# Moving the end columns of the last stage to ScalarE, adding products of the identity on an idle TensorE, and reordering a stack load in a four-stage image kernel

## What was changed

In the last stage ScalarE multiplies the end columns, in place of GpSimd, at three places of its program, and GpSimd issues half of the shifted copies. Products of the identity (fp16, 128x256, results never read) are added to TensorE at five places of attention and the deformable stage. SyncE loads stack 0 before it stores the maps of tile 2. ScalarE evacuates the maps of tile 3 before the first relus, and rounds the corners of tile 1 before the maps of tile 2. One semaphore is merged into another, with its counts adjusted.

```diff
 # attention, GpSimd, VectorE and TensorE: wide_ready is merged into rel_ready
-            pool.wait_ge(wide_ready, 2)
+            pool.wait_ge(rel_ready, 2)
...
-                    pe.wait_ge(rel_ready, 4)
+                    pe.wait_ge(rel_ready, 6)
 # attention, TensorE
             norm.gather(pe)
+            keep_busy(nc, ov[1], ident, 20)
             pe.wait_ge(scaled, 1)
...
                     project_values(g)
+            keep_busy(nc, ov[1], ident, 56)
             for w in range(-AHEAD, NWIN + 1):
...
                     scores(w + 2, 1)
+
+            pe.wait_ge(exp_done, 8 * NWIN)
+            keep_busy(nc, sc[1][:, 0, :], ident, 20)
 # deformable stage, SyncE
             load_patch(0)
+            load_stack(sp, 0)
             store_maps(2)
-            load_stack(sp, 0)
             load_stack(sp, 1)
 # deformable stage, TensorE
             norm.gather(pe)
+            keep_busy(nc, ops, ident, 30)
             pe.wait_ge(pads_done, 3)
...
             spread(0)
+            keep_busy(nc, ops, ident, 6)
             for t in range(DTILES):
 # deformable stage, ScalarE
+            high(1)
             bias_maps(2)
-            high(1)
+            bias_maps(3)
             for b in (2, 3):
                 relu(0, b)
 
-            biased, highs, prepared = {(0, 0): 3}, {(0, 5): 2}, {(0, part): (2, part) for part in range(4)}
+            biased, highs, prepared = {}, {(0, 5): 2}, {(0, part): (2, part) for part in range(4)}
 # last stage
+        def shift(eng, i, quarters, done):
+
+            first, end = runs[i]
+            eng.wait_ge(xn_ready, pieces_until[i])
+            for b in quarters:
+                run = xn[C * b:C * b + C, first:end]
+                copies = bass.AP(run.tensor, run.offset, [run.ap[0], [1, 3], [1, end - first]])
+                eng.dma_start(xs[0:3 * C, b, :, :].rearrange("p r c -> p (r c)")[:, first:end], copies).then_inc(done[i], 16)
 # last stage, SyncE
-            for i, (first, end) in enumerate(runs):
-                sp.wait_ge(xn_ready, pieces_until[i])
-                for b in range(NB):
-                    ...
+            for i in range(len(HCHUNKS)):
+                shift(sp, i, range(NB // 2), shifted)
 # last stage, ScalarE
+            def ends(i):
+
+                act.wait_ge(shifted[i], 16 * (NB // 2))
+                act.wait_ge(shifted_rest[i], 16 * (NB // 2))
+                r0, r1 = HCHUNKS[i]
+                for side, (a, b) in enumerate(((r0, r1), (max(r0 - 1, 0), r1 if r1 == HR else r1 - 1))):
+                    columns = xs[0:3 * C, :, a:b, (W - 1) * side]
+                    nc.scalar.activation(columns, columns, ACT.Copy, scale=inner[:, side:side + 1]).then_inc(xs_ready, 1)
...
-            for u in range(len(units)):
+            for u in range(4):
+                hidden(u)
+            ends(0)
+            for u in range(4, len(units)):
                 hidden(u)
             take(0)
+            ends(1)
             take(1)
             spectra(0)
+            ends(2)
 # last stage, GpSimd
-            for i, ((first, end), (r0, r1)) in enumerate(zip(runs, HCHUNKS)):
-                pool.wait_ge(shifted[i], 16 * NB)
-                for side, (a, b) in enumerate(((r0, r1), (max(r0 - 1, 0), r1 if r1 == HR else r1 - 1))):
-                    ends = xs[0:3 * C, :, a:b, (W - 1) * side]
-                    nc.gpsimd.tensor_scalar(ends, ends, inner[:, side:side + 1], None, ALU.mult).then_inc(xs_ready, 1)
+            pool.wait_ge(padded, 4)
+            for i in range(len(HCHUNKS)):
+                shift(pool, i, range(NB // 2, NB), shifted_rest)
```

More of the change, by code:

```diff
@@ L210, in stage_attention @@
         normed, pt_ready, even_ready, odd_ready = sem("normed"), sem("pt_ready"), sem("even_ready"), sem("odd_ready")
-        pv_done, wide_ready, masked, res_step = sem("pv_done"), sem("wide_ready"), [sem("masked0"), sem("masked1")], sem("res_step")
+        pv_done, masked, res_step = sem("pv_done"), [sem("masked0"), sem("masked1")], sem("res_step")
         v_loaded = [sem(f"v_loaded{i}") for i in range(VSRING)]
@@ L375, in _ @@
             for b in range(2):
-                nc.vector.tensor_copy(hm_wide[:, b, :, :], hm[:, :].unsqueeze(2).broadcast_to([P, HEADS, Q64])).then_inc(wide_ready, 1)
+                nc.vector.tensor_copy(hm_wide[:, b, :, :], hm[:, :].unsqueeze(2).broadcast_to([P, HEADS, Q64])).then_inc(rel_ready, 1)
             nc.vector.tensor_scalar(relhw[:, :, :], relc[:, :].unsqueeze(2).broadcast_to([P, WIN, WIN]),
                                     half[:, 0:1], None, ALU.mult).then_inc(rel_ready, 1)
-            dve.wait_ge(rel_ready, 1)
+            dve.wait_ge(rel_ready, 3)
             nc.vector.scalar_tensor_tensor(relhw[:, :, :], relc[:, :].unsqueeze(1).broadcast_to([P, WIN, WIN]),
@@ L386, in _ @@
                 if y == 0:
-                    dve.wait_ge(rel_ready, 2)
+                    dve.wait_ge(rel_ready, 4)
                     nc.vector.tensor_copy(rel_pairs[:, :, :], relhw[:, :, :]).then_inc(rel_ready, 1)
-                    dve.wait_ge(rel_ready, 3)
+                    dve.wait_ge(rel_ready, 5)
                     nc.vector.tensor_tensor(rel_pairs[2 * C:P, :, :], relhw[2 * C:P, :, :], rel_pairs[2 * C:P, :, :], ALU.subtract).then_inc(rel_ready, 1)
@@ L393, in _ @@
                     rest_queries(2 * y + h)
-            dve.wait_ge(wide_ready, 2)
+            dve.wait_ge(rel_ready, 2)
             for w in range(-AHEAD, NWIN + 1):
@@ L1849, in stage_fftconv @@
         prod = [sb(f"prod{i}", [P, 2, NB, HID]) for i in range(2)]
-        shifted, xs_ready = [ctx.enter_context(nc.semaphore(f"fc_shifted{i}")) for i in range(len(HCHUNKS))], ctx.enter_context(nc.semaphore("fc_xs_ready"))
+        shifted, shifted_rest = ([ctx.enter_context(nc.semaphore(f"fc_{n}{i}")) for i in range(len(HCHUNKS))] for n in ("shifted", "shifted_rest"))
+        xs_ready = ctx.enter_context(nc.semaphore("fc_xs_ready"))
         runs = [(W * r0 - (r0 > 0), W * r1 - (r1 < HR)) for r0, r1 in HCHUNKS]
@@ L1882, in _ @@
             sp.wait_ge(padded, 4)
-            for i, (first, end) in enumerate(runs):
-                sp.wait_ge(xn_ready, pieces_until[i])
-                for b in range(NB):
-                    run = xn[C * b:C * b + C, first:end]
-                    copies = bass.AP(run.tensor, run.offset, [run.ap[0], [1, 3], [1, end - first]])
-                    sp.dma_start(xs[0:3 * C, b, :, :].rearrange("p r c -> p (r c)")[:, first:end], copies).then_inc(shifted[i], 16)
+            for i in range(len(HCHUNKS)):
+                shift(sp, i, range(NB // 2), shifted)
             for n, (j0, j1) in enumerate(MERGES):
```

## The program it belongs to

```python
def reference(x, ...):                  # x: 4 images, 32 channels, 96 x 96
    x = x + halo_attention(_gn(x), ...) # blocks of 8x8 queries, windows of 14x14 keys, 4 heads, relative positions
    x = x + deform_conv(_gn(x), ...)    # 3x3 offsets and sigmoid masks, four-corner sampling, contraction
    x = x + fourier(_gn(x), ...)        # rfft2, spectral weights, irfft2, plus a small dense correction
    x = x + fft_conv(_gn(x), ...)       # below
    return x

def _L3_conv_ref(x, w_hidden, b_hidden, w_dw, b_dw, w_out, b_out):
    hidden = _conv(x, w_hidden) + b_hidden[None, :, None, None]
    dw = _conv(hidden, w_dw, groups=w_dw.shape[0], padding='SAME') + b_dw[None, :, None, None]
    q, k, v = jnp.split(dw, 3, axis=1)
    ...                                 # 8x8 patches of q and k
    out = jnp.fft.irfft2(q_fft * k_fft, s=(PS, PS))
    ...
    output = v * out
    return _conv(output, w_out) + b_out[None, :, None, None]
```

## Baseline

| what | value |
|---|---|
| median of 3 runs | 494.52 us (493.69 to 497.04) |
| the profiled execution | 493.33 us; span of its slowest core 491.4 us |
| spans of the 8 cores | 482.1 to 491.4 us |
| busy: TensorE, VectorE, ScalarE, GpSimd | 410.7 (84%), 350.8 (71%), 286.1 (58%), 206.9 (42%) us |
| attention's windows | about 42 to 226 us |
| deformable stage | about 228 to 376 us, its 48 steps from 273 us |
| last stage | about 423 us to the end |
| mean granted TensorE clock | 0.941 of full speed on the slowest core |

### One profiled run, no edit

How to read it: one execution, slowest core, us unless ns; L and a number is a source line. 1 busy time by engine, 2 the same in 40 slices (tenths; PEclk the granted TensorE clock), 3 DMA queues, 4 the chain that set the end, 5 groups by cost and what they waited for, 6 DMA issues and landing times. The chain is left out here.

```text
span 491.4 us, 14280 instructions; the slowest of 8 cores (482.1 to 491.4 us)
## 1 busy us (share of the span) xinstructions
PE 410.7 (84%) x5593; PEld 278.5 (57%) x5593; DVE 350.8 (71%) x766; ACT 286.1 (58%) x894; POOL 206.9 (42%) x175
## 2 busy tenths in 40 slices
PE   0574997999999999984999698989888398788997
PEld 0253774776777767762333253555555296357885
DVE  2734995999999999986143475879998162873885
ACT  1263995998999989983172577588553112241322
POOL 0005985888898989872005351543400000051000
PEclk9995998999999999998799799999999788897999
DMA  5096784022143311002534856297451220060000
GB/s 136 30 193 150 172 221 112 27 73 71 61 143 119 120 42 34 28 10 50 127 110 102 176 180 160 78 165 154 116 81 35 54 65 3 5 165 1 2 17 32
DMA packets 39415, 44.46 MB, mean 90 GB/s; under 512 B 11632, under 2 KB 34169, under 8 KB 38969
## 3 DMA queue, kind: packets, MB, share of 16 engines
q1 hardware_dynamic: 35788, 36.39, 30.8%
q0 software_dynamic: 2304, 6.43, 4.8%
q10 hardware_dynamic: 1248, 0.64, 0.5%
HBM read 28.87 MB, written 12.51 MB: 84 GB/s over the span
## 5 line engine op out<-in xcount | busy, mean ns | idle before, releaser
L451 ACT ACTIVATE at_probs<-at_sc,at_nmx 128x196 f32<-128x196 f32 x288 | 120.8, 432 | 22.1 <-DVE at_nmx L333 21.7
L302 POOL TENSOR_TENSOR at_probs<-at_probs,at_rs 128x784 f32<-128x784 f32 x72 | 113.7, 1579 | 26.7 <-DVE at_rs L338 26.7
L530 PE MATMUL at_pt<-ident,at_probs 128*98 128x128 f32 x576 | 78.4, 280 | 6.9 <-DVE at_pts L343 4.0
L530 PEld LDWEIGHTS at_pt<-ident,at_probs 128*98 128x98 f32 x576 | 61.1, 130 | 29.0 <-issue 25.6
L333 DVE TENSOR_REDUCE at_nmx<-at_sc 128x4 f32<-128x784 f32 x72 | 69.2, 962 | 3.4 <-PE at_sc L518 3.3
L1027 ACT ACTIVATE dn_mix<-dn_mps 128x432 f32<-128x432 f32 x96 | 46.4, 531 | 42.5 <-PE dn_mps L886 42.3
L517 PE MATMUL at_sc<-at_k_pairs,at_qw 128*128 128x196 f16 x288 | 57.7, 258 | 9.8 <-DVE at_qw L231 7.9
L451 ACT ACTIVATION_READ_ACCUMULATOR at_probs<-at_sc,at_nmx 128x1 f32 x288 | 60.6, 210 | 0.0
L231 POOL TENSOR_TENSOR at_qw<-at_q_pairs,at_hm_wide 128x512 f16<-128x512 f16 x36 | 41.7, 1162 | 40.3 <-DMA at_q_pairs<-attention_queries 39.9
L518 PE MATMUL at_sc<-at_rel_pairs,at_qw 128*128 128x196 f16 x288 | 57.1, 253 | 0.0
L1125 DVE TENSOR_SCALAR dn_mix<-dn_mps 128x432 f32<-128x432 f32 x96 | 53.3, 596 | 3.1 <-PE dn_mps L886 3.0
(11 more groups left out here) (212 smaller groups left out, 616.0 us busy)
## 6 DMA issues: line engine op xcount, KB each, us to landing
fw_memory<-in_spectral SPq DMA_DIRECT2D x8, 512.0 KB, 3.7
at_vs<-attention_values SPq DMA_DIRECT2D x72, 49.0 KB
deform_corners<-dn_split POOLq DMA_DIRECT2D x10, 243.0 KB, 4.0
at_q_pairs<-attention_queries SPq DMA_DIRECT2D x12, 192.0 KB, 7.2
dn_patch<-deform_pixels SPq DMA_DIRECT2D x6, 384.0 KB
dn_offs<-deform_maps POOLq DMA_DIRECT2D x4, 486.0 KB, 7.1
dn_stack<-deform_corners SPq DMA_DIRECT2D x8, 216.0 KB
attention_values<-at_vrow SPq DMA_DIRECT2D x6, 256.0 KB, 8.2
```

What stands on the lines that cost most here:

```text
L302: nc.gpsimd.tensor_tensor(probs[s][p][:, :, :, :], probs[s][p][:, :, :, :], rs[s][:, 2 * p:2 * p + 2, :].unsqueeze(3).broadcast_to([P, 2, ...
L451: nc.scalar.activation(probs[s][p][:, b, j, :], sc[p][:, b, NK * j:NK * j + NK], ACT.Exp, bias=nmx[s][:, 2 * p + b, j:j + 1], accum_out=su ...
L530: mm = nc.tensor.transpose(pt[b % 2][0:HK, o:o + P], probs[s][p][:, b % 2, j, HK * c:HK * c + HK], ident)
```

## On the chip

The edit saved 1.3% of the run time.

| | before | changed |
|---|---|---|
| median, six runs of each | 494.75 us (492.26 to 498.34) | 488.31 us (486.31 to 494.97) |
| ratio to before | | 0.9873, interval 0.983 to 0.9916 |
| span of the slowest core in the profile | 491.4 us | 485.1 us |
| mean granted TensorE clock, 8 cores | 0.936 to 0.951 | 0.954 to 0.968 |

The change saves 6.4 us, 1.3%. Ratios, and all times and mean spans from here on, leave out executions in a slower state of the chip (over 1.5% above the fastest of their kernel, or with one die over 1% longer at a lower granted clock). In a later series the same pair gave 493.2 and 488.3 us, ratio 0.9922 (0.9883 to 0.996).

A forecast was written before the change was run, and what follows sets the result against it. At each place touched, TensorE was taken to be idle or at a low clock after idling. Terms of 5.2, 2.5, 1.5 and 3 us sum to 12.2, less 1.2 for cores not limited there: 483.5 us, range 479 to 489.

The forecast's parts named there:

- Last stage: Third projection behind GpSimd's end columns: 2.1 us of wait, 2.8 us of slow products, 0.3 from two queues, 5.2 us saved.
- two queues: Last stage: sharing the shifted copies between two queues was counted as 0.3 us saved.
- Entry of the deformable stage: 234 to 240 us, TensorE busy at clock 0.59: added products keep the clock up, first maps come sooner, 2.5 us saved.
- Stack 0: Deformable stage: load issued ahead of tile 2's stores lands before TensorE asks, ending a 3.3 us wait; 3 us counted.
- up to 2 more at the higher clock: Deformable stage, stack 0: up to 2 us beyond the 3.3 us wait, as the clock fell in that wait.
- Attention: First windows ran at clock 0.50, sharing the path with maxima and exponentials: 1.5 us saved; products at its own entry nothing.
- The other side: Last stage: GpSimd's copies land late, ScalarE stands, added products overrun idle time at low clock: 497 us; slower by over 1%: 0.02.

## Afterwards

### Why the prediction was right in its direction and in half of its sum

The forecast was 483.5 us, 11 us faster; 488.31 us was measured, 6.4 us faster, inside the range of 479 to 489 by 0.7 us. The largest part of the measured gain comes from the last stage, which takes 62.2 us in place of 66.5 in the mean of the cores; its part of the change alone gave a ratio of 0.9924, 3.8 us, and a mean span of the cores 2.9 us shorter. Most of what was gained early in the deformable stage was given back at one wait, and that is why the rest is small.

**Last stage: right, a little too large.** The prediction counted 2.1 us of wait, 2.8 us of slow products and 0.3 us from two queues, 5.2 us. On the slowest core before, TensorE waited 2.08 us for the end columns and then ran 24 products in 5.49 us at a clock of 0.50; after, they follow at once in 2.88 us. The mean gain is 4.3 us because not every core had the whole loss: seven had the wait, three of them ran the 24 products in 5.49 us, three in 4.33 to 4.58 and one in 2.94. Core 3 of the kernel before had neither the wait nor the slow products, and took 62.2 us for the stage already then. Its timeline:

```profile
439.49 4.13 POOL L1944 TENSOR_SCALAR fc_xs<-fc_xs,fc_inner 96x20 f32<-96x20 f32 x4 [2.71 <-DMA fc_xs<-fc_xn]
442.45 1.09 PE L2045 MATMUL fc_fps<-fc_qk,fc_dft 64*64 64x256 f32 x16
443.47 2.94 PE L2025 MATMUL fc_qps<-fc_wk,fc_xs 99*128 99x128 f32 x24
```

GpSimd's four multiplications took 4.13 us there and 7.30 us on the slowest core. Two queues gave nothing, where 0.3 us was counted: the first end columns were multiplied 10.5 us after the stage's entry before and 10.6 us after, in the mean of the cores. The Trainium skill, "DMA: Bandwidth & Descriptors", section "Issuing engines are not separate DMA queues", says that issuing from several engines saves only the time to initiate; the trace doesn't show even that as a gain. A term that the prediction lacked made up for it: the two multiplications before the first projection take 0.55 us on ScalarE, where GpSimd took 1.24 to 1.31 us on seven cores, and TensorE begins its first projection 0.5 us sooner.

**Entry of the deformable stage: right where it acts, and partly lost later.** The prediction had 2.5 us for keeping the clock up. The first maps came 2.5 us earlier in the mean of the cores (14.5 us after the stage's entry before, 12.0 us after), since the granted clock went from 0.59 to 1.00 between 234 and 240 us; without the added products they came at 14.2 us. Without them the changed kernel's stage was 1.1 to 2.3 us longer and the mean span of the cores about 2.5 us, uncertain by about 1. Part of the gain only lengthened the wait described next, ScalarE's for the corners of tile 2: 4.9 us in the mean of the cores without the products, 5.8 and 5.2 us in two executions with them. At the stage's entry 24 products took 3.94 us after TensorE had waited 3.44 us for VectorE, and 2.15 us with that gap filled. The Trainium skill, "TensorE: Matmul & The Clock Gate", section "HAM oscillation", describes work that starts cold after each wait for data; the trace agrees.

**Stack 0: the step that failed.** The prediction counted 3 us for the load of stack 0 ahead of tile 2's map stores, and saw only that the arrival of tile 2's offsets would not move. TensorE's wait of 3.3 us did go, the first step began 6.1 us earlier, and the offsets did not move. But the eight steps of tile 0 hang on more than their first. Five steps in, ScalarE rounds the corners of tile 2, in order between two relus that TensorE needs; GpSimd computes these corners, and stood in its own order behind the landing of tile 3's maps, whose stores are issued by SyncE behind stack 1 and patch 1. ScalarE's wait there was 0 to 2.0 us before and is 4.8 to 6.6 us after, and TensorE lost 4.9 us on the slowest core. It also lost its clock once more: the prediction's "up to 2 more at the higher clock" was gained at the first step (0.51 before, 1.00 after, from 44 to 48 us after the stage's entry) and paid again behind the new wait (1.00 before, 0.52 after, from 60 to 64 us). Two runs show it from both sides. With the load put back, the first step was 3.8 us later, the rounding at the same place (58.1 and 58.0 us after the entry), the clock behind it 1.00, and the stage 0.9 to 2.1 us shorter; the mean span of the cores was 8.0 us below before, where the changed kernel's was 5.3. So the early load was not a gain of 3 us, and by these numbers, from two series, a loss of 1 to 3. With GpSimd's multiplication moved ahead of that landing and nothing else changed, the wait was 0.29 us on the slowest core, the clock stayed at 1.00, the stage was 6.0 to 6.5 us shorter, and in the series run side by side the kernel took 482.5 us against 488.3. An earlier series of the same edit gave the changed kernel's ratio, 0.987, from two executions, but a mean span as far below before, 10.8 us, as the later one.

The early load also delays what stands behind it in SyncE's queue. From the first store of tile 2's maps to GpSimd's next transfer, which waits for them, it was 3.1 us in the mean of the cores before and 5.5 us after; with the load put back it was 3.3 us. That is why the offsets did not move: the stores began 2.5 us earlier than before, and GpSimd's transfer behind them came 37.2 us after the entry before and 37.1 us after, and at 34.9 us with the load put back.

**Attention: 1.5 us counted, nothing that can be told.** The clock was held (0.50 to 1.00 from 42 to 44 us on the slowest core, and 0.50 again without the products) and the first exponentials came about 0.4 us sooner after the first scores (2.5 and 2.1 us). From the first scores to the last product the windows took 180.2 us in the mean of the cores both before and after. The stage lies between 209 and 221 us from core to core over all kernels run, a scatter far above a gain of this size.

**The other side.** The way to a slower time was copies issued by GpSimd that land late with ScalarE standing behind them. ScalarE waited 0.53 us for them once on the slowest core, and 0.71 us at the most on any core of the two profiled executions; it did not happen. The prediction looked for ScalarE's order as a danger in the last stage, and it was one in the deformable stage.

### What to carry to other kernels

When an early wait is taken away, follow every engine's program from there to the next thing that comes from another engine or from memory, and look which of them did not move: the first 6 us gained here ended in front of one. A wait that stands in an engine's program ahead of work that others need is moved behind that work before transfers are reordered; moving one multiplication in GpSimd's order shortened the mean span by 5.4 us, and the whole reordering, without the added products, left it where the last stage's part alone had it (2.8 and 2.9 us below before). Time each stage on every core, and take the mean span of the cores beside the slowest: the scatter of one stage hid, in the time of the slowest core, what these showed.

### What was not expected of the hardware

The six GpSimd multiplications of end columns, of 96x20 or 96x16 elements, took 0.35 us at the least, 0.74 us in the median and 5.91 us at the most on the slowest core. The long one began in a stretch in which VectorE was busy without a pause (8.55 us of multiply-adds from 434.48 us), and ended 0.2 us after it. On seven cores the longest was 5.3 to 6.1 us; on core 3, under the same VectorE work, it was 1.11 us. The Trainium skill, "GPSIMD Engine Reference", section "Specifications", says that GpSimd contends with VectorE for SBUF when a VectorE instruction has two SBUF inputs; the slow one agrees, and core 3 shows that it doesn't hit each time. ScalarE does two such multiplications in 0.55 us in the changed kernel, with VectorE as busy.

The same idle time of TensorE doesn't always cost the clock. Before the third projection the kernel before left it idle for 2.1 us on seven cores: on core 6 the 24 products after it took 5.49 us, at a clock of 0.50, and on core 5, after a wait of 2.09 us, 2.94 us:

```profile
433.80 1.09 PE L2045 MATMUL fc_fps<-fc_qk,fc_dft 64*64 64x256 f32 x16
436.98 2.94 PE L2025 MATMUL fc_qps<-fc_wk,fc_xs 99*128 99x128 f32 x24 [2.09 <-POOL fc_xs L1944]
```
